# Random-feature attention stage: root on ScalarE, features turned ahead of outputs, two buffers for keys and values

### Which function is being tuned?

```python
q = (x @ Wq.T + bq).reshape(b, s, H, D).transpose(0, 2, 1, 3)
k = (x @ Wk.T + bk).reshape(b, s, HKV, D).transpose(0, 2, 1, 3)
v = (x @ Wv.T + bv).reshape(b, s, HKV, D).transpose(0, 2, 1, 3)
q = q * cos + _rotate_half(q) * sin
k = k * cos + _rotate_half(k) * sin
k, v = jnp.repeat(k, 2, axis=1), jnp.repeat(v, 2, axis=1)

def _softmax_kernel(x, R):
    n = jnp.sqrt(jnp.sum(x * x, axis=-1, keepdims=True))
    x = x / jnp.maximum(n, 1e-06)
    p = jnp.einsum('...d,ed->...e', x, R)
    return jnp.concatenate([jnp.sin(p), jnp.cos(p)], axis=-1) / math.sqrt(F)

qp, kp = _softmax_kernel(q, rand_matrix), _softmax_kernel(k, rand_matrix)
kv = jnp.einsum('bhsf,bhsd->bsfd', kp, v)     # a 16x16 matrix per token, summed over heads
out = jnp.einsum('bhsf,bsfd->bhsd', qp, kv)
return out.reshape(b, s, HID) @ Wo.T + bo     # reshaped without a transpose back
```

### What does the change do?

The inverse length is no longer GpSimd's power: ScalarE takes a square root and VectorE a reciprocal, so ScalarE changes between the function Sqrt and the function Sin. `KB` and `VB` get a second buffer each (the second `VB` lies in weights that this stage does not use), and the scores get PSUM banks of their own, which the turned pairs used before. The loop becomes two parts. First all projections, rotations, lengths and angles; then scores, the features' turn of the next pair, and outputs, pair after pair. The lengths of the last pair are taken ahead of the phases of the third. The four sums with X come at the end of VectorE's list.

```diff
--- before.py
+++ after.py
@@ -199,6 +199,7 @@
         VR = at.take(2, 2 * OCT, HD)
         QKT = at.take(2, 4 * OCT, NQK)
         VB = at.take(2 * OCT, P)
+        KB2 = at.take(4 * OCT, OCT, NKV)
         SSZ = at.take(2, 2 * OCT, 2, NH)
         YT = at.take(DK, BATCH, NH, SEQ // HD)
         WQ = at.take(DK, QKV)
@@ -637,6 +638,14 @@
         ATT_CREDITS = {}
         PAIRS = TILES // 2
         ATT_LOADS = 6 + NKV
+        KBS = [KB, KB2]
+        VBS = [VB, W1[:, :, :].rearrange("p j c -> p (j c)")[:, 0:4 * OCT * P].bitcast(fp32).rearrange("p (n c) -> p n c", c=P)]
+
+        def load_features(eng, i, j):
+
+            eng.dma_start(QKR[:, i % 2, j, :].rearrange("p (t e) -> p t e", t=OCT),
+                          feat[i, :, :, :].rearrange("t n (h e) -> (n h) t e", e=HD)[j * P:(j + 1) * P, :, :]
+                          ).then_inc(sem("qk_loaded"), 16)
 
         def att_vector(dve):
             ln_vector(dve, 1, AXN)
@@ -678,7 +687,7 @@
 
                 dve.wait_ge(sem("a_sq"), i + 1)
                 if i:
-                    dve.wait_ge(sem("a_inv"), i)
+                    dve.wait_ge(sem("a_norm"), i)
                 dve.tensor_reduce(ANS, RSQ.rearrange("p a (h e) -> p (a h) e", e=HD), AX.X,
                                   ALU.add).then_inc(sem("a_ss"), 1)
                 dve.wait_ge(sem("a_ss"), i + 1)
@@ -687,6 +696,8 @@
             def phases(i):
 
                 phv = PH.rearrange("p a h e -> p (a h) e")
+                dve.wait_ge(sem("a_norm"), i + 1)
+                dve.reciprocal(ANI, ANI).then_inc(sem("a_inv"), 1)
                 dve.wait_ge(sem("a_inv"), i + 1)
                 dve.wait_ge(sem("a_proj"), i + 1)
                 if i:
@@ -703,9 +714,9 @@
             def spread_keys(i):
 
                 dve.wait_ge(sem("a_qkt"), i + 1)
-                if i:
-                    dve.wait_ge(sem("a_s"), i)
-                dve.tensor_tensor(KB, QKT[:, i % 2, :, NH:NQK].unsqueeze(2).broadcast_to([P, 4 * OCT, OCT, NKV]),
+                if i > 1:
+                    dve.wait_ge(sem("a_s"), i - 1)
+                dve.tensor_tensor(KBS[i % 2], QKT[:, i % 2, :, NH:NQK].unsqueeze(2).broadcast_to([P, 4 * OCT, OCT, NKV]),
                                   MKT.unsqueeze(1).unsqueeze(3).broadcast_to([P, 4 * OCT, OCT, NKV]),
                                   ALU.mult).then_inc(sem("a_kb"), 1)
 
@@ -717,8 +728,8 @@
                     dve.wait_ge(sem("a_made"), 1)
                 for half in range(2):
                     part = slice(half * SP, (half + 1) * SP)
-                    ins = dve.tensor_copy(SSZ[part, i % 2, :, half, :].rearrange("p (a n) h -> p a n h", a=2),
-                                          ps[part, 6:8, 3 * P:HALF].rearrange("p a (n h) -> p a n h", h=NH))
+                    ins = dve.tensor_copy(SSZ[part, i % 2, :, half, :],
+                                          ps[part, 3 + i % 2, 0:DIM].rearrange("p (n h) -> p n h", h=NH))
                 ins.then_inc(sem("a_sev"), 1)
 
             def add_bias(m):
@@ -726,24 +737,41 @@
                                           BO.unsqueeze(1).broadcast_to([P, 2, DIM]), ALU.add))
 
             dve.wait_ge(sem("a_xf"), 2)
-            for i in range(PAIRS + 2):
-                if i < PAIRS:
-                    bias(i)
-                    values(i)
-                if i >= 2:
-                    keep_scores(i - 2)
-                if i < PAIRS:
-                    rotate(i)
-                    lengths(i)
-                    add_bias(i)
-                    phases(i)
-                if 1 <= i <= PAIRS:
-                    spread_keys(i - 1)
-            for m in range(PAIRS):
+            def add_out(m):
                 dve.wait_ge(sem("y_ready"), m + 1)
-                vs.wait(dve)
                 vs.step(dve.tensor_tensor(X[:, 2 * m:2 * m + 2, :], ps[:, 1 + m, :].rearrange("p (a d) -> p a d", a=2),
                                           X[:, 2 * m:2 * m + 2, :], ALU.add))
+
+            def rotated(i):
+                bias(i)
+                values(i)
+                rotate(i)
+
+            def measured(i):
+                lengths(i)
+                add_bias(i)
+
+            rotated(0)
+            measured(0)
+            for i in range(1, PAIRS - 1):
+                rotated(i)
+                phases(i - 1)
+                measured(i)
+            rotated(PAIRS - 1)
+            measured(PAIRS - 1)
+            phases(PAIRS - 2)
+            spread_keys(0)
+            phases(PAIRS - 1)
+            keep_scores(0)
+            spread_keys(1)
+            keep_scores(1)
+            spread_keys(2)
+            keep_scores(2)
+            spread_keys(3)
+            keep_scores(3)
+            vs.wait(dve)
+            for m in range(PAIRS):
+                add_out(m)
             vs.wait(dve)
 
         def att_pool(pool):
@@ -768,18 +796,12 @@
             pool.tensor_tensor(MVT, MVH[:, 0, :], MVH[:, 1, :], ALU.add)
             pool.drain().then_inc(sem("a_made"), 1)
             ln_pool(pool, 1)
-            for i in range(PAIRS):
-                pool.wait_ge(sem("a_ssm"), i + 1)
-                if i:
-                    pool.wait_ge(sem("a_ph"), i)
-                pool.tensor_tensor(ANI, ANS, mhalf[:, 0:2 * NQK], ALU.pow).then_inc(sem("a_inv"), 1)
 
         def att_scalar(act):
             for n in range(2):
                 act.wait_ge(sem("xt_ready"), 2 * 1 + n + 1)
                 act.activation(AXF[:, :, n * HALF:(n + 1) * HALF], ps[:, 4 + 2 * n:6 + 2 * n, :],
                                ACT.Copy).then_inc(sem("a_xf"), 1)
-            act.activation(warm[:, 0:1], ones[:, 0:1], ACT.Sin)
             act.wait_ge(sem("a_made"), 1)
 
             def squares(i):
@@ -787,6 +809,12 @@
                 if i:
                     act.wait_ge(sem("a_ss"), i)
                 act.activation(RSQ, AQK, ACT.Square).then_inc(sem("a_sq"), 1)
+
+            def roots(i):
+                act.wait_ge(sem("a_ssm"), i + 1)
+                if i:
+                    act.wait_ge(sem("a_ph"), i)
+                act.activation(ANI, ANS, ACT.Sqrt).then_inc(sem("a_norm"), 1)
 
             def keep_rotated(i):
                 act.wait_ge(sem("a_rott"), i + 1)
@@ -807,10 +835,10 @@
             def spread_values(i, places):
 
                 act.wait_ge(sem("v_loaded"), 16 * (i + 1))
-                if i:
-                    act.wait_ge(sem("a_out"), i)
+                if i > 1:
+                    act.wait_ge(sem("a_out"), i - 1)
                 for t in places:
-                    ins = act.activation(VB[:, :, t * HD:(t + 1) * HD], VR[:, i % 2, :, :], ACT.Copy, scale=MVT[:, t:t + 1])
+                    ins = act.activation(VBS[i % 2][:, :, t * HD:(t + 1) * HD], VR[:, i % 2, :, :], ACT.Copy, scale=MVT[:, t:t + 1])
                 ins.then_inc(sem("a_vbd"), 1)
 
             def features(i):
@@ -827,19 +855,48 @@
                 act.activation(QKT[:, i % 2, :, :].rearrange("p (a n) h -> p a (n h)", a=2), ps[:, 6:8, 0:3 * P],
                                ACT.Copy).then_inc(sem("a_qkt"), 1)
 
-            for i in range(PAIRS + 2):
-                if i < PAIRS:
-                    squares(i)
-                    keep_rotated(i)
-                if i >= 2:
-                    keep_out(i - 2)
-                if 1 <= i <= PAIRS:
-                    spread_values(i - 1, range(0, OCT // 2))
-                if i < PAIRS:
-                    features(i)
-                if 1 <= i <= PAIRS:
-                    keep_features(i - 1)
-                    spread_values(i - 1, range(OCT // 2, OCT))
+            def measured(i):
+                if i:
+                    act.wait_ge(sem("a_norm"), i)
+                act.activation(warm[:, 0:1], ones[:, 0:1], ACT.Sqrt)
+                roots(i)
+                keep_rotated(i)
+
+            def sines(i):
+                if i:
+                    act.wait_ge(sem("a_feat"), i)
+                act.activation(warm[:, 1:2], ones[:, 0:1], ACT.Sin)
+                features(i)
+
+            first, second = range(0, OCT // 2), range(OCT // 2, OCT)
+            squares(0)
+            measured(0)
+            squares(1)
+            sines(0)
+            measured(1)
+            squares(2)
+            spread_values(0, first)
+            sines(1)
+            measured(2)
+            squares(3)
+            spread_values(0, second)
+            measured(3)
+            keep_features(0)
+            sines(2)
+            sines(3)
+            spread_values(1, first)
+            keep_features(1)
+            spread_values(1, second)
+            keep_out(0)
+            keep_features(2)
+            spread_values(2, first)
+            spread_values(2, second)
+            keep_out(1)
+            keep_features(3)
+            spread_values(3, first)
+            spread_values(3, second)
+            keep_out(2)
+            keep_out(3)
 
         def att_tensor(pe):
             ln_tensor(pe, 1, AXN)
@@ -883,14 +940,14 @@
```

(71 more changed lines are left out.)

### What did one profiled run look like?

How to read it: one execution, slowest core, us unless ns; L and a number is a source line. 1 busy time by engine, 2 the same in 40 slices (tenths; PEclk the granted TensorE clock), 3 DMA queues, 4 the chain that set the end, 5 groups by cost and what they waited for, 6 DMA issues and landing times. The chain is left out here.

```text
span 1035.5 us, 18188 instructions
## 1 busy us (share of the span) xinstructions
PE 876.7 (85%) x5308; PEld 705.4 (68%) x5344; DVE 801.4 (77%) x1292; ACT 604.4 (58%) x1038; POOL 340.8 (33%) x292
## 2 busy tenths in 40 slices
PE   4836576978598737999999999999999999999695
PEld 3734366856487525777777777877777777777485
DVE  5994543289854564999999999999999999998654
ACT  2511322134364246787777777877777777777373
POOL 2334333033366402323232232332232323232374
PEclk9976665689699669999999999999999999999898
DMA  5001522010000122222222222222222222221001
GB/s 198 0 22 40 77 42 36 1 61 0 1 1 0 41 52 73 81 67 88 66 82 74 77 78 77 80 79 74 73 81 73 81 73 82 73 74 41 0 1 41
DMA packets 71619, 58.52 MB, mean 57 GB/s; under 512 B 37344, under 2 KB 53472, under 8 KB 71456
## 3 DMA queue, kind: packets, MB, share of 16 engines
q1 hardware_dynamic: 71584, 58.08, 19.2%
HBM read 53.61 MB, written 4.46 MB: 56 GB/s over the span
## 5 line engine op out<-in xcount | busy, mean ns | idle before, releaser
L1567 DVE SCALAR_TENSOR_TENSOR arena<-ps,arena 128x511 f32<-128x511 f32 (+2 forms) x192 | 143.2, 746 | 27.4 <-ACT arena L1405 12.0
L1513 POOL TENSOR_TENSOR HL<-arena,HH 128x512 fp32r<-128x512 f32 x64 | 84.4, 1319 | 222.0 <-ACT HH L1397 182.0
L1531 POOL TENSOR_TENSOR arena<-arena 128x512 f32<-128x512 f32 x64 | 83.3, 1302 | 215.7 <-ACT arena L1446 215.7
L1586 DVE TENSOR_TENSOR arena<-arena 128x384 f32<-128x384 f32 (+2 forms) x192 | 127.3, 718 | 16.2 <-ACT arena L1441 16.2
L1330 PE MATMUL ps<-arena 128*128 128x256 f32 x512 | 127.4, 391 | 0.2 <-DVE arena L1617 0.2
L1575 DVE TENSOR_TENSOR arena<-arena 128x512 f32<-128x512 f32 x128 | 118.0, 923 | 0.0
L1275 PE MATMUL ps<-XH,HH 128*128 128x512 f32 x256 | 112.8, 441 | 3.6 <-POOL HL L1513 3.6
L1411 ACT ACTIVATE arena<-ps 128x512 f32<-128x512 f32 x128 | 76.0, 594 | 65.5 <-PE ps L1295 65.3
L1330 PEld LDWEIGHTS ps<-arena 128*128 128x128 f32 x512 | 91.6, 188 | 19.6 <-issue 5.3
L424 PE MATMUL ps<-XH,ring 128*128 128x512 f32 x224 | 91.9, 410 | 14.8 <-DVE arena L518 12.1
L1275 PE MATMUL ps<-XL,HH 128*128 128x512 f32 x256 | 101.1, 395 | 0.0
(11 more groups left out here) (211 smaller groups left out, 1914.7 us busy)
## 6 DMA issues: line engine op xcount, KB each, us to landing
arena<-in_w_zx SPq DMA_DIRECT2D x64, 256.0 KB, 2.9
arena<-cs_rows SPq DMA_DIRECT2D x64, 256.0 KB
arena<-in_w_out SPq DMA_DIRECT2D x64, 128.0 KB, 8.7
W<-in_w SPq DMA_DIRECT2D x1, 2304.0 KB, 10.2
arena<-in_w_gu SPq DMA_DIRECT2D x1, 1536.0 KB, 15.1
feature_rows<-arena SPq DMA_DIRECT2D x8, 192.0 KB, 2.6
arena<-feature_rows SPq DMA_DIRECT2D x24, 64.0 KB, 3.0
X<-in_x SPq DMA_DIRECT2D x1, 1024.0 KB, 5.8
```

The source lines that it names most:

```text
L1513: pool.tensor_tensor(WL[:, u % 2, :, :], WZX[:, u % 2, :, :], WH[:, u % 2, :, :].bitcast(fp32), ALU.subtract).then_inc(sem("m_wl"), 1)
L1531: pool.tensor_tensor(YA[:, back, :], YA[:, back, :], YQ[:, u % 2, :], ALU.add).then_inc(sem("m_ya"), 1)
L1567: dve.scalar_tensor_tensor(CV[:, u, s:SEQ], ps[:, BX, 0:SEQ - s], CVP[:, ds(t.tile(front, u), 1), TAPS - 1 - s:TAPS - s].squeeze(1), CV[:, ...
L1586: ins = dve.tensor_tensor(XW[:, u, lo:lo + n, :].rearrange("p c (h e) -> p c h e", h=2), blocks(XTK[:, u, 0:n * P]), D6[:, front, lo:lo + ...
```

### How fast was the old version?

| | before |
|---|---|
| median of 3 runs, us | 1033.58 |
| profiled execution, us | 1037.25 |
| its span, us | 1035.5 |
| its mean granted TensorE clock, share of full speed | 0.895 |
| busy PE / DVE / ACT / POOL, us | 876.7 / 801.4 / 604.4 / 340.8 |
| instructions | 18188 |

### What was expected?

It took one pair's chain of waits in attention, with no engine full, as the bound. Third-pair scores at about 151 us against 175.1, then an unchanged 33.8 us, gave 24 us less: 1009 us, range 1001 to 1018.

### What happened to the run time?

Run time went down by 2.8%.

| | before | after |
|---|---|---|
| median, us | 1033.94 (4 runs, 1033.27 to 1034.68) | 1006.51 (4 runs, 1004.08 to 1008.61) |
| profiled execution, us | 1037.25 | 1005.52 |
| its span, us | 1035.5 | 1003.8 |
| its mean granted clock | 0.895 | 0.916 |
| first bias of the attention stage, us | 87.37 | 87.61 |

The ratio is 0.972, 95% interval 0.9696 to 0.9744, so 26.5 to 31.4 us less. From the first bias to the first instruction of the next stage the attention took 121.63 us (209.00 - 87.37) before and 87.78 us after: 33.85 us less.

What follows compares the result with a forecast made beforehand.

Steps and rivals of the forecast that it cites:

- power (8.40 us) and outputs (6.87 us, with 2.80 us of angles behind them) overlap: Attention stage, third pair: GpSimd's power and TensorE's older outputs run together, so taking away one alone would bring little.
- the first part at 10.8 us a pair: Attention's front part: projection 5.5, turning 1.5, copying out 1.0 and angles 2.8 us make about 10.8 us per pair.
- the last angles ending at 126 us: Attention's front part: four rounds from the first bias at 87.4 us put the last angles at about 126 us.
- a round of scores, turn and outputs at 12.5 us: Attention's second part: scores 2.7 to 3.6, turn 1.5, outputs 6.9, score copy about 1 us; about 12.5 us each.
- TensorE at its lower clock throughout: TensorE staying at its lower clock, named with late feature transfers as a likelier, smaller miss to the slower side.
- 33.8 us from the third pair's scores to the last sum: Attention's end: the same scores, outputs and output projections stand in series, so 33.8 us as before.
- Its sum was 24 us: Attention stage: third pair's scores at about 151 us against 175.1 before, the rest unchanged, so 24 us less.
- six changes of ScalarE's function: ScalarE between root and sine: at 5 us each on the chain, 30 us lost, about 1040 us; held unlikely.

### Why the prediction of the whole held, and where its sum failed

The main cause of the measured time is the new order, in which TensorE's long work on an older pair no longer stands between a pair's turning and its angles. With order and buffers changed and GpSimd's power kept, the kernel took 1014.64 us in place of 1034 to 1035, and the stage 101.56 us in place of 121.63. With the root alone moved to ScalarE it took 1034.5 us, ratio 0.9994 with an interval from 0.998 to 1.0008: nothing. Both together took 1006.51 us and 87.78 us. The distance from the third pair's bias to the fourth's shows where the order acts: 27.50 us before (123.54 to 151.04), 12.14 us in the new order with the power kept, 8.61 us with both. The stage, from its first bias to the first instruction of the next, in us:

| | old order | new order and buffers | gain of the order |
|---|---|---|---|
| power on GpSimd | 121.63 | 101.56 | 20.07 |
| root on ScalarE | 118.27 | 87.78 | 30.49 |
| gain of the root | 3.36 | 13.78 | |

Of the order's gain the second buffers are 5.8 us: with one each, and all else changed, the stage took 93.57 us and the kernel 1009.96. The scores' own PSUM banks and the later place of the sums with X came in with the order in every run, so their share of it is not known.

- **The prediction said that power (8.40 us) and outputs (6.87 us, with 2.80 us of angles behind them) overlap, and that taking away one alone would bring little.** Right for the power: 3.36 us of the stage, nothing of the whole. Wrong for the other side: with the power kept, the new order still took 20.07 us off the stage. The overlap was read in the third pair, where the power ended at 140.7 and the angles at 142.0 us, and was carried over to the whole stage. It holds for the start of the phases there; the new order also frees what stands behind them, since projections run ahead and scores and outputs no longer wait between new pairs.
- **It took the first part at 10.8 us a pair, with the last angles ending at 126 us.** Too slow by 4.8 us. The biases came 8.6 us apart and the last angles ended at 121.2 us. The term at fault is TensorE's chain, priced by rows at its lower clock: projection 5.5, turn 1.5, angles 2.8 us. Once they ran ahead, the projections took 3.67, 3.65 and 4.80 us, the turns 0.82 to 0.87 us, and the angles 1.55, 2.12, 1.55 and 2.82 us. From 87 to 122 us the granted clock was 0.90, where from 87 to 123 us it had been 0.70. The wait that sets the pace was another one too: VectorE was busy for 33.67 of these 35.00 us and had no idle time from the second bias on, while TensorE waited 3.62 us in front of the second pair's angles. So 8.6 us are VectorE's own work on a pair, and by these rows a still shorter projection would not have made the first part shorter.
- **It took a round of scores, turn and outputs at 12.5 us.** Measured 11.67 us: the copy of the scores had been added, but the turn of the next pair's features hides it. The round is TensorE's own work: it was busy for all 24.00 us from 133 to 157 us, at a granted clock of 0.50 (1.2 GHz). The prediction named TensorE at its lower clock throughout as a way to a smaller miss on the slower side; these rounds ran at it and were still shorter than forecast. With that turn put behind the outputs a round took 16.15 us, the stage 103.65 and the kernel 1019.71 us, so the place of the turn is a large part of the gain: 13.4 us in the three rounds.
- **It took 33.8 us from the third pair's scores to the last sum, as before.** Measured 30.4 us (144.83 to 175.25). The last outputs took 3.65 us in place of 5.88, and the last output projection 3.72 in place of 6.17, at a granted clock of 1.00 (2.4 GHz) from 166.4 to 174.6 us, where it had been 0.62 over the same work (195.4 to 208.9 us). The clock rose behind the first output projection, which took 6.59 us in place of 4.64 and so gave part of this back. The same outputs took 6.87 us at 0.50.
- **Its sum was 24 us.** The stage gave 33.85 us, the kernel 27.4 by the medians and 31.7 by the spans of the two profiled runs. The nearly 10 us that the sum was short are 4.8 us of the first part, 1.4 us of the rounds, 3.4 us behind them, and 0.2 us of a later first bias. So 1009 us (range 1001 to 1018) came near 1006.51 partly by luck: the stage's sum was 10 us short, and part of the stage's gain does not show in the whole. Of the difference, the traces show 1.66 us in the state-space stage (630.32 against 628.66 us) and 0.7 us in the last part of the kernel; the other stages differ by under half a microsecond. The rest lies between profiled runs and medians: the profiled execution was 3.3 us above its median before and 1.0 us below it after. Why the state-space stage is longer is open.
- **It held six changes of ScalarE's function for harmless unless they cost about 5 us each.** Right: there are six loads in the stage, 1.28 us each, and the one below lies wholly in a wait. The next one ahead of a root does not: it starts at 101.20 us and the root at 102.61, though the lengths are ready at 101.39. It cost the stage nothing that shows, as VectorE worked on without a gap. The Trainium skill, "ScalarE: Activation LUTs", section "What ACT_TABLE_LOAD costs", gives about 1283 ns for a load, with which the trace's 1283 ns agree, and about 2.66 us for a whole switch with its drain. The rows below show less: the load starts 0.02 us after the squares end, and the next activation 1.30 us after the load's start.

ScalarE's timeline in the kernel after, around the first load:

```profile
88.66 0.84 ACT L811 ACTIVATE arena<-arena 128x768 f32<-128x768 f32 x1 [4.08 <-DVE arena L660]
...
89.52 1.28 ACT L861 ACT_TABLE_LOAD   x1
...
90.82 0.20 ACT L861 ACTIVATE warm<-ones 128x1 f32<-128x1 f32 x1
...
92.81 0.24 ACT L817 ACTIVATE arena<-arena 128x48 f32<-128x48 f32 x1 [1.79 <-DVE arena L694]
```

After the load ScalarE still waits 1.79 us for the lengths: the one-element activation ahead of the wait pulls the load off the chain.

TensorE at the end of the stage, before (its first two lines) and after:

```profile
187.84 4.64 PE L915 MATMUL ps<-arena 128*128 128x256 f32 x16
...
195.41 5.88 PE L904 MATMUL ps<-arena 128*128 128x32 f32 x32 [0.96 <-DVE arena L720]
...
160.03 6.59 PE L972 MATMUL ps<-arena 128*128 128x256 f32 x16
...
166.47 3.65 PE L961 MATMUL ps<-arena,W 128*128 128x32 f32 x32
```

### What carries over to other kernels?

When an idle stretch has two covers of about equal length, price each alone and both together, and in each turn of the loop, not in one: here the root was worth 3.4 us of the stage in the old order and 13.8 us in the new. In a software pipeline look first at what an in-order engine does for an older item between two steps of the newest one, and put the short step that feeds other engines (here a turn of 1.5 us) ahead of the long one (6.9 us). Price TensorE's work in a new order by rows at both clock levels, and take the two sums as ends of the range. Add up the other engines' work on an item as well: once TensorE's chain (10.8 us by the old rows) is shorter, the next full engine sets the pace, here VectorE with 8.6 us.

### What did the runs show of the hardware?

TensorE stayed at its lower clock while its record had no gap. Windows of the kernel after (stretch, its length, then busy us and counts of PE, PEld, DVE, ACT and POOL, granted clock, DMA share, GB/s), first the stretch of the projections, behind the same stretch of the kernel before:

```profile
87.00:123.00 36.00, 19.77 (x59) 12.32 (x58) 17.85 (x27) 8.99 (x17) 16.80 (x2) 0.70 0.29 45
...
87.00:122.00 35.00, 24.29 (x114) 15.92 (x114) 33.67 (x54) 22.55 (x42) 0.00 (x0) 0.90 0.47 68
```

And the stretches of scores and outputs, of the first output projection, and of the last outputs:

```profile
133.00:145.00 12.00, 12.00 (x108) 11.83 (x108) 3.14 (x3) 4.66 (x11) 0.00 (x0) 0.50 0.50 55
145.00:157.00 12.00, 12.00 (x112) 11.90 (x114) 3.14 (x3) 4.92 (x11) 0.00 (x0) 0.50 0.00 1
...
160.00:166.00 6.00, 6.00 (x16) 4.80 (x15) 1.54 (x3) 0.00 (x0) 0.00 (x0) 0.51 0.00 0
166.00:171.00 5.00, 4.31 (x36) 4.12 (x36) 0.69 (x1) 0.60 (x1) 0.00 (x0) 1.00 0.00 0
```

The end of the stage, from the last outputs on, before and after:

```profile
195.40:208.90 13.50, 12.04 (x48) 10.44 (x48) 2.76 (x4) 0.60 (x1) 0.00 (x0) 0.62 0.00 0
...
166.40:174.60 8.20, 7.44 (x50) 6.54 (x48) 1.42 (x3) 0.60 (x1) 0.00 (x0) 1.00 0.00 0
```

From 133 to 157 us TensorE is busy throughout, nearly all of it with scores and outputs, whose matmuls are 16 and 32 wide with a weight load each, and the grant is 0.50, the level of 1.2 GHz. With projections 512 wide between gaps (87 to 122 us, 69% busy) it is 0.90; in the kernel before, where TensorE was busy for 55% of that stretch, it was 0.70. Behind the first output projection, 256 wide, it is 1.00, the level of 2.4 GHz, and the same outputs took 3.65 us in place of 6.87. That the kind of matmul keeps the clock down was not tested by a run. The Trainium skill, "TensorE: Matmul & The Clock Gate", section "What's actually happening", says that the throttled state is the default and that activity releases it; in these windows a full busy record alone did not.

In the kernel before ScalarE went from Silu to Sine and back to Silu without a load in the trace. With a square root in between, the next stage's loop held three loads of 1.28 us (at 186.6, 198.4 and 213.5 us), and they were gone once a Silu was issued ahead of it, with one load in front of that Silu (at 167.86 us). The Trainium skill, "ScalarE: Activation LUTs", section "Table sets: the hidden batching unit", says that tables are loaded as named sets and not by function; the traces agree.
